# Four x buffers instead of three, half of GpSimd's DMA scratch, and moved layernorm statistics

### Which function is being tuned?

```python
# x: (16, 2048, 1024) float32, 16 heads of 64
def attn(x):                       # of the normalised x
    q, k, v = split(x @ w_qkv.T + b_qkv)      # heads apart
    q, k = rope(q, k)
    scores = where(causal, q @ k.T / 8, -inf)
    return (softmax(scores) @ v) @ w_out.T + b_out

def ffn(x):                        # two halves of 512
    real, imag = split(x)
    return concat(real @ Wr.T - imag @ Wi.T + br,
                  real @ Wi.T + imag @ Wr.T + bi)   # Wr, Wi unfolded from small cores

x = x + attn(layernorm(x))
y = x + ffn(layernorm(x))
```

### What was edited?

`xr` gets four buffers instead of three; the plan, which asks whether a buffer is free before it places a fill, is made with four as well. The scratch memory of GpSimd's DMAs goes from 16384 to 8192. The statistics of the first layernorm go from 3.5 beats ahead of their transpose to 2.5, and those of the second, which ran directly behind the residual addition, get a place of their own at 2.5 beats ahead of theirs.

```diff
--- before.py
+++ after.py
@@ -20,7 +20,7 @@
 MASKED = 30000.0
 
 LAG = 4
-NP, NPT, NX, NO, NH, NST = 3, 5, 3, 3, 2, 6
+NP, NPT, NX, NO, NH, NST = 3, 5, 4, 3, 2, 6
 KR = 6
 
 
@@ -349,12 +349,12 @@
                     self.dve.setdefault((k, half), []).append(key)
                 if key[0] == "XT":
                     n = self.xorder.index(key)
-                    st.append((p - 3.5, ("ST",) + key[1:3]))
                     (pool if n >= NFIRST else sp).append((p - 6.5, ("LD", n)))
                 if key[0] == "OP" and key[3] == 0:
                     n = self.xorder.index(key[:3])
                     pool.append((p - 2.5, ("LD", n)))
                 if key[0] in ("XT", "X2"):
+                    st.append((p - 2.5, ("ST",) + key))
                     rs.append((p - 2.0, ("RS",) + key))
                     ln.append((p - 1.0, ("LN",) + key))
                     if key[0] == "XT":
@@ -413,7 +413,7 @@
     fills, num, nth = P.fills, P.num, P.nth
     NSTEP = 4 * NB
     nc = bass.Bass("TRN2", target_bir_lowering=False,
-                   dynamic_dma_scratch_size=16384)
+                   dynamic_dma_scratch_size=8192)
 
     d_x = nc.dram_tensor("x", [NB, T, D], F32, kind="ExternalInput").ap()
     d_w = nc.dram_tensor("wg", [4, D, 768], F32, kind="ExternalInput").ap()
@@ -877,8 +877,6 @@
                     e.wait_ge(*x_loaded(xn))
                 e.wait_ge(s_fill, j + 1)
                 e.tensor_tensor(x, x, gb[j % 2][0:128, 0:SPW], ALU.add).then_inc(s_x2, 1)
-                if half == 1:
-                    statistics(("X2", b, tt))
 
             def result(key):
                 j = num[key]
@@ -902,7 +900,7 @@
                     if key[0] == "PV":
                         divide(key)
                     elif key[0] == "ST":
-                        statistics(("XT",) + key[1:])
+                        statistics(key[1:])
                     elif key[0] == "OP":
                         residual(key)
                     elif key[0] == "FF":
```

### Where does the old version spend its time?

One profiled execution on the slowest core, in us unless ns is written; L12 is line 12 of the kernel. 1 busy time (PEld: TensorE's weight loads), 2 busy tenths in 40 slices (PEclk: granted clock), 3 DMA queues, 4 the chain that ended last, 5 costly groups with the idle time before them and its releaser, 6 DMA issues.

```text
span 1801.0 us, 32979 instructions; the slowest of 8 cores (1772.9 to 1801.0 us)
## 1 busy us (share of the span) xinstructions
PE 1329.2 (74%) x9750; PEld 636.5 (35%) x9872; DVE 1022.8 (57%) x1930; ACT 1042.7 (58%) x1836; POOL 686.9 (38%) x737
## 2 busy tenths in 40 slices
PE   3377686747767566758788888886887788788875
PEld 2243343323333232324333433443343334333332
DVE  4155575736565554546565676566767564666652
ACT  3675574736565665546655556666766665555542
POOL 2544487856344314224224305344544437000000
PEclk9688788878887767879889999998888868889898
DMA  8169895957698567757757786989879986555741
GB/s 212 49 123 151 134 147 111 164 96 125 125 162 139 127 123 128 126 116 136 131 107 136 144 169 124 138 151 147 146 129 151 139 150 133 115 127 123 160 109 59
DMA packets 637067, 237.74 MB, mean 132 GB/s; under 512 B 610656, under 2 KB 618848, under 8 KB 636896
## 3 DMA queue, kind: packets, MB, share of 16 engines
q1 hardware_dynamic: 608496, 161.62, 53.0%
q0 software_dynamic: 28400, 74.02, 18.7%
HBM read 65.69 MB, written 16.78 MB: 46 GB/s over the span
## 4 chain that ended last, share of the span: by engine, by line
PE 32%; issue 15%; DMA 14%; POOL 13%; DVE 11%; ACT 11%; SPq 3%; ACTq 0%; DVEq 0%; POOLq 0%
PE gb L664 7%; DMA ptS<-pS 7%; PE gb L732 5%; DVE mnS L807 5%; PE sc L644 5%; PE gb L718 4%; ACT pS L944 4%; DMA xr<-x 3%; PE gb L706 3%; PE gb L675 3%; DVE lnS L860 2%; POOL stg L1096 2%; DMA wS<-wg 2%; POOL eoF L1091 2%; SPq L606 2%
## 5 line engine op out<-in xcount | busy, mean ns | idle before, releaser
L944 ACT ACTIVATE pS<-sc,mnS 128x1024 bf16<-128x1024 f32 (+7 forms) x768 | 648.9, 866 | 500.0 <-DVE mnS L811 209.7
L807 DVE TENSOR_REDUCE mnS<-sc 128x1 f32<-128x1024 f32 (+7 forms) x640 | 627.4, 993 | 238.0 <-PE sc L652 145.6
L644 PE MATMUL sc<-kS,qS 64*128 64x512 bf16 (+3 forms) x1280 | 372.2, 379 | 85.7 <-ACT pS L944 84.5
L664 PE MATMUL gb<-xT,wS 128*128 128x512 bf16 x952 | 281.6, 446 | 104.7 <-DMA wS<-wg 48.0
L1087 POOL TENSOR_TENSOR eoT<-eoF,s 128x512 f32<-128x512 f32 x64 | 73.9, 1155 | 541.6 <-ACT eoF L981 539.9
L706 PE MATMUL gb<-vS,ptS 128*128 128x65 bf16 x4352 | 189.7, 202 | 66.7 <-DMA ptS<-pS 31.4
L706 PEld LDWEIGHTS gb<-vS,ptS 128*128 128x128 bf16 x4352 | 166.1, 103 | 139.3 <-issue 139.1
L664 PEld LDWEIGHTS gb<-xT,wS 128*128 128x128 bf16 x1024 | 106.4, 111 | 235.4 <-issue 170.3
L644 PEld LDWEIGHTS sc<-kS,qS 64*128 64x128 bf16 x1280 | 79.6, 95 | 260.0 <-issue 234.3
L732 PE MATMUL gb<-wtS,x2T 128*128 128x512 bf16 x491 | 135.0, 423 | 48.0 <-ACT x2T L1014 35.7
L981 ACT ACTIVATE eoF<-gb,bcolsS 128x512 f32<-128x512 f32 x128 | 87.5, 686 | 124.0 <-PE gb L664 70.7
(11 more groups left out here) (61 smaller groups left out, 1445.1 us busy)
## 6 DMA issues: line engine op xcount, KB each, us to landing
xr<-x POOLq DMA_DIRECT2D x48, 512.0 KB, 5.0
y<-xr POOLq DMA_DIRECT2D x32, 512.0 KB, 3.5
wS<-wg POOLq DMA_DIRECT2D x64, 192.0 KB, 8.5
qS<-stg POOLq DMA_DIRECT2D x64, 128.0 KB, 3.1
kS<-stg POOLq DMA_DIRECT2D x64, 128.0 KB, 3.2
xr<-x SPq DMA_DIRECT2D x11, 512.0 KB, 7.2
ptS<-pS SPq DMA_TRANSPOSE x352, 4.2
ptS<-x SPq DMA_DIRECT2D x5, 512.0 KB, 9.6
```

The costliest lines, as they stand in the source:

```text
L644: mm = e.matmul(sc[0:128, o + c0:o + c0 + cw], q3[r0:r0 + 64, tt // 4, h // 2, 128 * (tt % 4):128 * (tt % 4) + 128], k3[r0:r0 + 64, (4 * s ...
L664: mm = e.matmul(bank[0:128, 0:SPW], w3[:, c, c0:c0 + 128], xT3[:, c, SPW * sp:SPW * sp + SPW], start=(c == 0), stop=(c == 7))
L807: e.tensor_reduce(m[:, i:i + 1], sc[0:128, slot(sl):slot(sl) + w], AX.X, ALU.min).then_inc(s_min, 1)
L944: e.activation(out=pS[k % NP].ap()[:, at:at + w], in_=sc[0:128, slot(sl) + col:slot(sl) + col + w], func=AF.Exp, scale=-1.0, bias=m[:, mc: ...
```

### What were the times without the change?

| | before |
|---|---|
| median of 3 runs | 1799.53 us (1799.3 to 1815.39) |
| the profiled execution | 1802.54 us, span of its slowest core 1801.0 us |
| spans of the eight cores | 1772.9 to 1801.0 us |
| granted TensorE clock, by core | 0.837 to 0.856 of full speed |
| TensorE matmul busy | 1329.2 us, 74% |
| VectorE busy | 1022.8 us, 57% |
| ScalarE busy | 1042.7 us, 58% |
| GpSimd busy | 686.9 us, 38% |
| DMA queue of the software (GpSimd's) | 28400 packets, 74.02 MB, 18.7% of 16 engines |
| DMA queue of the hardware | 608496 packets, 161.62 MB, 53.0% of 16 engines |

### What was predicted before the run?

No single engine was taken to bound the kernel, but a chain hopping between engines; 1799.5 us less 25 us for late loads of x gave 1774.5, predicted as 1775 us, range 1738 to 1812.

### Did it help?

The kernel now needs 3.0% less time.

| | before | after |
|---|---|---|
| median of five runs | 1807.92 us (1799.3 to 1838.18) | 1750.36 us (1746.56 to 1776.85) |
| ratio of the times | | 0.9698, 95% interval 0.9637 to 0.9758 |
| the profiled execution | 1802.54 us, span 1801.0 us | 1749.02 us, span 1747.5 us |
| spans of the eight cores | 1772.9 to 1801.0 us | 1738.9 to 1747.5 us |

The change is 3.0% faster. The three runs of the table before are among the five here.

What follows compares the result with a forecast made beforehand.

Steps and rivals of the forecast that it cites:

- late loads of x in the stretch from 560 to 1080 us: Second sequence's rows loaded and normalised: the fourth buffer issues loads one turn earlier, returning 25 of 38.95 us.
- the second layernorm's statistics are the same work: Statistics directly behind the residual: moving them leaves the work the same, so nothing was counted.
- The last stretch may give a few us: End of the kernel: it may give a few us more, left out of the sum.
- half the scratch holds up the weight loads: GpSimd's bursts of eight: TensorE's 48.0 us wait doubles, giving 1822.5 us; slower by over 1% had 0.16.

### Why was the prediction right, and where its sum was wrong?

Places in the work are given in beats, the kernel's 352 steps of scores; the gain at a beat is the start of its first exponential against that of before. The main cause, shown by parts: two changes take idle time from VectorE's queue, and with it from the softmax behind it: VectorE waits less for late loads of x, and the minima no longer stand behind the second layernorm's statistics. Moving the statistics of both layernorms alone gave a ratio of 0.976 (0.969 to 0.983); the fourth buffer alone, with half the scratch, gave 0.981 (0.976 to 0.986); both, with the fills planned as for three buffers, so that each keeps its old place, gave 0.968 (0.960 to 0.976), which is all that the change measured, 0.970 (0.964 to 0.976).

- **Forecast: 1775 us, 25 us gained from late loads of x in the stretch from 560 to 1080 us.** Faster was right and 1750 us lies in the range, but the ratio asked for was 0.986, outside the measured interval: the gain was about twice as large. The mechanism of the term was right, and with the buffer alone so was its size: 28.0 us were gained by beat 160 (before, at 833 us), 3.3 us of them at the start. VectorE's wait for x in beats 112 to 160 fell from 42.7 to 14.0 us with it. Moving the first layernorm's statistics one beat later alone gave 18.5 us by the same beat, since it leaves a late load more time (42.7 to 17.9 us). The two hide the same waits: with both, the other statistics moved as well and the old plan, 31.9 us were gained and not their sum. In the change itself the stretch gave only 10.3 us (2.0 us gained at beat 112, 12.3 us at beat 208), for a reason given below; that the time still fell into the range is owed to terms that the sum left at nothing, and to that extent it is luck.
- **Forecast: the second layernorm's statistics are the same work, so they count for nothing.** This is the step that failed. With them alone moved the kernel took 1786.39 and 1782.48 us in two runs, beside 1800.55 us and more before, and by the median of the cores it ended 20.8 us earlier. The work is the same, but behind the residual it started when the output projection had just ended a wait and the next minimum was ready: in one such place ScalarE's idle time before its exponential was 4.72 us, and 2.38 us with the statistics moved. Over beats 304 to 351 its wait for the small minimum fell from 50.5 to 35.9 us. The sum of busy time could not show this; the order in the queue did.
- **Forecast: the last stretch may give a few us, left out.** The tail, from the start of the last beat to the end, fell from 81.8 to 60.1 us (medians of the cores), but not through the loads: with four buffers and the old plan it stayed at 81.8 us, and with the statistics moved as well at 80.6 us. It is the new plan, which leaves 24 fills instead of 29 behind the scores. On the slowest core, four buffers with the old plan and then the whole change (us, PE busy, PEld, DVE, ACT and POOL busy with counts, granted clock, DMA share, GB/s):

```profile
1688.00:1771.00 83.00, 55.89 (x316) 25.82 (x320) 27.43 (x54) 23.36 (x42) 5.82 (x11) 0.89 0.28 84
```

```profile
1687.40:1748.00 60.60, 42.19 (x274) 20.43 (x272) 23.10 (x46) 19.89 (x34) 4.26 (x8) 0.95 0.31 95
```

  The windows run a little past the ends of the tails. They differ by 22.4 us, of which 13.7 us are busy time of TensorE and the rest its idle time. The five fills that the new plan had already put under the scores are some 8 us of the busy time (an estimate: four fills that follow each other every 1.94 us in this tail, and a transpose of 0.61 us). Part of the rest is the clock: with the old plan TensorE stands idle before the last tile, and its granted clock from 1750 to 1760 us is 0.50, so that a fill takes nearly twice the 1.89 us that the last fills of the whole change took.

```profile
1752.06 1.01 PE L695 MATMUL gb<-identS,xh 128*128 128x128 bf16 x8 [5.43 <-ACT xh L1046]
1754.99 3.57 PE L740 MATMUL gb<-wtS,x2T 128*128 128x512 bf16 x8 [1.91 <-ACT x2T L1022]
```

- **Not forecast: the new plan pays this back in the middle.** It lets an output projection take a buffer ten beats earlier, and the last two transposes of x go from beats 155.0 and 155.5 to 161.5 and 163.5, where loads of x stand between stores and rotary steps in GpSimd's queue. From beat 155 to 165 the gain over before fell from 35.4 to 7.6 us, and it was 12.3 us at beat 208; in the same kernel with the fills planned as for three buffers it was 28.8, 32.1 and 32.6 us at these beats. VectorE's waits for x in beats 152 to 208 of the whole change (with the plan of three VectorE waited there for no load of x):

```profile
DVE lnS L860 <- DMA xr<-x: 20.2, 3, 12.8
...
DVE xr L879 <- DMA xr<-x: 2.7, 1, 2.7
```

  The longest of them in GpSimd's queue and then in VectorE's:

```profile
819.32 1.15 POOL L1085 TENSOR_TENSOR eoT<-eoF,s 128x512 f32<-128x512 f32 x1 [5.98 <-ACT eoF L979]
...
825.35 1.26 POOL L1094 TENSOR_TENSOR stg<-eoF,eoT 128x512 bf16<-128x512 f32 x1
827.27 1.21 POOL L1109 DMA_DIRECT2D qS<-stg  x2 [0.66 <-POOL stg L1094]
828.38 1.74 POOL L542 DMA_DIRECT2D xr<-x  x3
```

```profile
832.94 1.29 DVE L860 BATCH_NORM_STATS2 lnS<-xr 128x6 f32<-128x512 f32 x2 [12.78 <-DMA xr<-x]
```

  GpSimd waited 6 us for a projection and rotated it for 7 us before it issued the load, and VectorE stood 12.78 us. From beat 351 the plan of four gains 21 us over before, and ahead of it it has lost 24 us to the plan of three (gains of 49.2 and 25.3 us at that beat): no net gain.
- **Rival: half the scratch holds up the weight loads, 1822.5 us.** Not at that price: with the scratch halved alone the ratio was 1.002 (0.999 to 1.005), and TensorE's wait for weights 50.0 us instead of 48.0. The Trainium skill, SBUF — State Buffer, section "SBUF size: 192, 224, or 256?", counts a descriptor scratch of 16 KiB in each partition. If the program's 16384 is that scratch in bytes, the run shows that half of it serves this kernel's transfers as well.

What stays open: the two statistics moves sum to 34.6 us and gave 44.7 us together, and the 10 us between open up after beat 160; no run tells whether that is more than the spread of single profiles. Whether the plan of four costs or gives a few us in sum can't be told from the ratios 0.968 and 0.970, whose intervals overlap, nor whether half the scratch costs up to 0.5%. A plan of three for the middle with that of four for the end was not run.

### What carries over to other kernels?

In an in-order queue, put work that nobody waits for soon behind the next item on the critical chain, not directly behind the item that produced its input; here the same 2 us of statistics lengthened a stall or not by place alone. A further buffer and a later use are two cures for the same late load, so their gains don't add. And when a scheduler knows the number of buffers, a new buffer moves all of its work: compare the traces beat by beat, since a total can hide 20 us lost in the middle and regained at the end.

### What did the runs show of the hardware?

- The scratch of GpSimd's DMAs could be halved at no measurable cost (1.002, 0.999 to 1.005), with weight loads issued in bursts of eight.
- TensorE's clock in the tail. Before, TensorE was idle 5.43 us for the last tile's normalisation, and the granted clock from 1783 to 1791 us was 0.52; the eight matmuls of a fill then took 3.57 us, against 1.89 us for a fill of the same kind before that gap, at a granted 1.00. In the changed kernel, where other fills stand in such gaps and the longest idle time of TensorE from 1700 us to its last matmul was 1.91 us, the granted clock was 1.00 from 1715 us until after that matmul (1741 us), and the last fills took 1.89 us. Before (the columns of the first row are those of the windows above):

```profile
1783.00:1791.00 8.00, 5.79 (x21) 2.56 (x22) 0.67 (x1) 1.66 (x3) 0.00 (x0) 0.52 0.00 0
```

```profile
1771.87 1.89 PE L732 MATMUL gb<-wtS,x2T 128*128 128x512 bf16 x8
...
1783.29 1.01 PE L687 MATMUL gb<-identS,xh 128*128 128x128 bf16 x8 [5.43 <-ACT xh L1038]
1786.22 3.57 PE L732 MATMUL gb<-wtS,x2T 128*128 128x512 bf16 x8 [1.92 <-ACT x2T L1014]
```

  The Trainium skill, TensorE: Matmul & The Clock Gate, section "Part 1: The HAM clock gate", names two levels, 1.2 GHz after idling and 2.4 GHz when busy; the 0.52 and 1.00 of these stretches agree with it.
